# DLRM tower on one core: early row reads moved to ACT's queue, the last two one-hot fields split by halves, transposes placed anew

**Profile.** The page is one execution under the profiler, slowest core; times in us unless marked ns, Lnnn a source line. Parts: engine busy times, 40 slices in busy tenths (PEclk is TensorE's granted clock), DMA queues, the critical chain, the costliest instruction groups (busy, mean ns, idle before and its releaser), DMA issues.

```text
span 549.1 us, 8448 instructions
## 1 busy us (share of the span) xinstructions
PE 490.2 (89%) x3208; PEld 238.2 (43%) x3208; DVE 345.1 (63%) x576; ACT 220.1 (40%) x313; POOL 315.8 (58%) x280
## 2 busy tenths in 40 slices
PE   3999999692999599977999919999999999999986
PEld 1555555351555255534555503345343444444334
DVE  5887676252675477616778005666878787878871
ACT  3222222111122122202221106557878787787862
POOL 4788778777877788777788778887730000000000
PEclk9999999975999799996999965559999999999997
DMA  7586759977469745885532534555756536742000
GB/s 203 175 225 181 191 142 191 193 108 169 130 191 149 221 116 133 170 122 147 148 100 71 100 90 90 132 132 119 151 135 150 124 76 113 124 96 53 2 0 0
DMA packets 64252, 70.89 MB, mean 129 GB/s; under 512 B 10016, under 2 KB 52214, under 8 KB 62388
## 3 DMA queue, kind: packets, MB, share of 16 engines
q1 hardware_dynamic: 55220, 60.76, 46.2%
q0 software_dynamic: 8704, 8.93, 9.2%
q10 hardware_dynamic: 288, 0.66, 0.5%
HBM read 49.53 MB, written 20.79 MB: 128 GB/s over the span
## 4 chain that ended last, share of the span: by engine, by line
PE 76%; DMA 15%; ACT 4%; DVE 3%; SPq 1%; issue 1%; DVEq 0%
PE work L601 37%; PE work L632 23%; DMA table<-tbl 11%; PE hid L651 6%; PE turn L615 3%; ACT onehot L421 3%; PE hid L645 3%; DMA rows_dram<-stage 2%; PE hid L659 1%; PE work L583 1%; DVE onehot L503 1%; PE hid L643 1%; DMA emb<-ids_by_field 1%; DMA moved<-rows_dram 1%; DVE table L486 1%
## 5 line engine op out<-in xcount | busy, mean ns | idle before, releaser
L382 POOL DMA_INDIRECT emb<-tbl,idx x272 | 315.1, 1158 | 88.0 <-issue 82.6
L601 PE MATMUL work<-onehot,parts 125*64 125x512 bf16 x2256 | 258.4, 390 | 27.3 <-DVE onehot L503 27.3
L518 DVE TENSOR_TENSOR onehot<-onehot 128x1024 f32<-128x1024 f32 x120 | 147.0, 1225 | 78.1 <-ACT onehot L421 70.7
L601 PEld LDWEIGHTS work<-onehot,parts 125*64 125x64 bf16 x2256 | 131.1, 113 | 147.0 <-ACT stage L406 28.6
L632 PE MATMUL work<-moved,w_sb 39*128 39x512 f32 x512 | 146.0, 699 | 15.6 <-DMA moved<-rows_dram 11.2
L503 DVE TENSOR_SCALAR onehot<-ids_all,row_of 125x1024 bf16<-125x1024 f16 x384 | 156.8, 479 | 2.0 <-PE work L601 1.9
L421 ACT ACTIVATE onehot<-work 128x1024 f32<-128x1024 f32 x128 | 126.3, 1023 | 53.4 <-PE work L632 52.3
L406 ACT COPY stage<-work 128x512 f32<-128x512 f32 x44 | 25.8, 586 | 197.1 <-PE work L601 193.8
L632 PEld LDWEIGHTS work<-moved,w_sb 39*128 39x128 f32 x512 | 49.1, 208 | 88.1 <-issue 46.5
L486 DVE TENSOR_TENSOR table<-table,parts 125x512 f32<-125x512 f32 (+1 forms) x22 | 16.3, 741 | 82.4 <-ACT parts L395 82.4
L395 ACT CAST parts<-table 125x512 bf16<-125x512 f32 (+1 forms) x22 | 14.5, 659 | 48.1 <-DMA table<-tbl 48.1
(11 more groups left out here) (24 smaller groups left out, 53.1 us busy)
## 6 DMA issues: line engine op xcount, KB each, us to landing
rows_dram<-stage SPq DMA_DIRECT2D x44, 256.0 KB, 2.8
moved<-rows_dram SPq DMA_DIRECT2D x44, 256.0 KB
ids_all<-ids_fp SPq DMA_DIRECT2D x21, 512.0 KB, 5.0
rows_dram<-turned_sb SPq DMA_DIRECT2D x32, 256.0 KB, 3.5
emb<-tbl,idx POOLq DMA_INDIRECT x272, 3.6
table<-tbl SPq DMA_DIRECT2D x14, 224.0 KB
moved<-rows_dram SPq DMA_DIRECT2D x6, 512.0 KB
table<-tbl SPq DMA_DIRECT2D x8, 280.0 KB
```

Source lines behind the costliest of these rows:

```text
L382: nc.gpsimd.indirect_dma_start(emb[:, q % EMB_IN, f, h, :], None, tables[f][:], bass.IndirectOffsetOnAxis(ap=idx[:, 2 * q + h, f:f + 1], a ...
L518: nc.vector.tensor_tensor(whole, first, squares[:, n % SQ_IN, :], ALU.add).then_inc(added, 1)
L601: last = nc.tensor.matmul(work[E * h:E * (h + 1), u % 4, :], parts[:, k % TABLES_IN, part, c * E:(c + 1) * E], onehot[0:ROWS, n % RING, h ...
```

**Starting point.**

| | before |
|---|---|
| time, median of 3 runs | 551.48 us (547.01 to 551.83) |
| profiled execution, its own time | 550.95 us |
| its span | 549.1 us |
| PE busy | 490.2 us (89%) |
| DVE, ACT, POOL busy | 345.1, 220.1, 315.8 us |
| shares of the chain that ended last | PE 76%, DMA 15%, of it table<-tbl 11% |
| one late unit of 60 picking matmuls (L601) | 6.6 us |
| start of the first product (L632) | 326.91 us |

**Computes.**

```python
def _L0_rec_ref(embeds, inner_w):                       # B = 2048 rows in all, 39 fields, E = 64, 128 units
    delta = jnp.einsum('uf,bfe->bue', inner_w, embeds)
    return jnp.sum(delta * delta, axis=-1)

e = jnp.stack([tbl_0[ids[:, 0]], tbl_1[ids[:, 1]], ..., tbl_38[ids[:, 38]]], axis=1)
z = _L0_rec_ref(e, L0_rec_inner_w)
z = z.reshape(z.shape[0], -1)
h = jnp.concatenate([z, dense_ctx], axis=1)
h = jnp.maximum(h @ W_top1 + b_top1, 0.0)               # 144 x 512
h = jnp.maximum(h @ W_top2 + b_top2, 0.0)               # 512 x 256
y = h @ W_top3                                          # 256 x 1
```

**Change tried.**

- The reads of pairs 0 and 1 are issued by ScalarE (`act`) on its own queue, at the units that `EARLY_READS` names: the gathered fields behind units 13 and 23, fields 0 to 15 behind units 32 and 34, fields 16 to 19 behind 39 and 40, and fields 20 and 21 behind 42 and 43, pair 0 first each time. Before, SyncE issued fields 0 to 7, 8 to 15, 16 to 20 and 21 for both pairs at once, and the gathered ones ahead of units 14 and 24.
- A read names its source as one run per field (32 KB), and a read of a single field is cut into 16 runs.
- The order of the last four units is (20, first half), (21, first half), (20, second half), (21, second half).
- Transposes are assigned to other units and slots; the one of pair 4's last field moves from unit 43 to the slots of the products. Pair 7's late read is issued in one slot.

```diff
-TURN_BEHIND_UNIT = {3: (0, 0), 5: (0, 1), 7: (0, 2), 9: (0, 3), 10: (0, 4),
+TURN_BEHIND_UNIT = {2: (0, 0), 4: (0, 1), 7: (0, 2), 9: (0, 3), 10: (0, 4),
                     12: (1, 0), 14: (1, 1), 16: (1, 2), 18: (1, 3), 19: (1, 4),
-                    21: (2, 0), 23: (2, 1), 25: (2, 2), 27: (2, 3), 28: (2, 4),
-                    30: (3, 0), 31: (3, 1), 33: (3, 2), 35: (3, 3), 36: (3, 4),
-                    37: (4, 0), 38: (4, 1), 40: (4, 2), 42: (4, 3), 43: (4, 4)}
-TURN_IN_SLOT = {(0, 0): (5, 0), (0, 4): (5, 1), (1, 0): (5, 2), (1, 4): (5, 3), (1, 5): (5, 4),
-                (2, 1): (6, 0), (2, 5): (6, 1), (3, 1): (6, 2), (3, 5): (6, 3), (3, 6): (6, 4),
-                (4, 2): (7, 0), (4, 6): (7, 1), (5, 2): (7, 2), (5, 6): (7, 3), (5, 7): (7, 4)}
-FIELDS_READ = ((0, 8, 8), (8, 16, 16), (16, 21, 21))
-GATHERED_READ = {7: 0, 12: 1}
+                    21: (2, 0), 23: (2, 1), 25: (2, 2), 28: (2, 3), 29: (2, 4),
+                    30: (3, 0), 32: (3, 1), 33: (3, 2), 35: (3, 3), 36: (3, 4),
+                    37: (4, 0), 39: (4, 1), 41: (4, 2), 43: (4, 3)}
+TURN_IN_SLOT = {(0, 0): (4, 4), (0, 2): (5, 0), (0, 6): (5, 1), (1, 1): (5, 2), (1, 5): (5, 3), (1, 6): (5, 4),
+                (2, 2): (6, 0), (2, 5): (6, 1), (3, 1): (6, 2), (3, 5): (6, 3), (3, 6): (6, 4),
+                (4, 2): (7, 0), (4, 5): (7, 1), (5, 1): (7, 2), (5, 5): (7, 3), (5, 6): (7, 4)}
+EARLY_READS = {13: (0, "gathered"), 23: (1, "gathered"), 32: (0, "head"), 34: (1, "head"),
+               39: (0, "next"), 40: (1, "next"), 42: (0, "last"), 43: (1, "last")}
 LATE = (6, 7)
-LATE_IN_SLOT = {(5, 0): (6, (0, 1, 2, 3, 4)), (6, 0): (7, (0, 1)), (6, 1): (7, (2, 3, 4))}
+LATE_IN_SLOT = {(5, 0): (6, (0, 1, 2, 3, 4)), (6, 0): (7, (0, 1, 2, 3, 4))}
...
+    sequence = [(k, g) for k in range(S - 2) for g in range(2)] + [(S - 2, 0), (S - 1, 0), (S - 2, 1), (S - 1, 1)]
+    unit_at = {kg: u for u, kg in enumerate(sequence)}
+    begins = [sum(blocks[k] for k, g in sequence[:u]) for u in range(UNITS + 1)]
+    HEAD = 16
...
+        def reads_of(gs):
+            whole = sum(len(fields_of(g)) == TURN for g in gs)
+            return (whole > 0) + (whole < len(gs))
+
+        EARLY_DMAS = 2 * (1 + 1 + 2 + reads_of(range(TURNS)))
+
+        def all_kept(engine, units):
+            for u in units:
+                engine.wait_ge(unit_kept[u % STAGES], units_out(u))
+
+        def all_turned(engine, q, gs):
+            for g in gs:
+                i = q * TURNS + g
+                engine.wait_ge(turn_out[i % TURNED_IN], turns_out(i))
+
+        def read_rows(engine, q, f0, f1, done):
+            for h in range(2):
+                to = moved[UP * h + f0:UP * h + f1, q % 2, :, :]
+                of = rows_dram[q, f0:f1, E * h:E * (h + 1), :]
+                if f1 - f0 == 1:
+                    engine.dma_start(to.rearrange("f (a e) b -> f a (e b)", a=HEAD),
+                                     of.rearrange("f (a e) b -> f a (e b)", a=HEAD)).then_inc(done, 16)
+                else:
+                    engine.dma_start(to.rearrange("f e b -> f (e b)"), of.rearrange("f e b -> f (e b)")
+                                     ).then_inc(done, 16)
+
+        def read_groups(engine, q, gs, done):
+            all_turned(engine, q, gs)
+            f0 = S + gs[0] * TURN
+            f1 = f0 + TURN * sum(len(fields_of(g)) == TURN for g in gs)
+            if f1 > f0:
+                read_rows(engine, q, f0, f1, done)
+            if reads_of(gs) > (f1 > f0):
+                read_rows(engine, q, f1, F, done)
...
-            def wait_turned(q, gs):
-                for g in gs:
-                    i = q * TURNS + g
-                    sp.wait_ge(turn_out[i % TURNED_IN], turns_out(i))
-
-            def wait_units(k, g):
-                for u in (2 * k + g, 2 * k + g - 2):
-                    if u >= 0:
-                        sp.wait_ge(unit_kept[u % STAGES], units_out(u))
-
-            def read_rows(q, f0, f1, done):
-                for h in range(2):
-                    sp.dma_start(moved[UP * h + f0:UP * h + f1, q % 2, :, :], rows_dram[q, f0:f1, E * h:E * (h + 1), :]
-                                 ).then_inc(done, 16)
-
-            def read_selected(f0, f1):
-                wait_units(f1 - 1, 0)
-                for q in range(2):
-                    read_rows(q, f0, f1, early_loaded[q])
-
-            def read_gathered(q, gs, done):
-                wait_turned(q, gs)
-                f0 = S + gs[0] * TURN
-                whole = [g for g in gs if len(fields_of(g)) == TURN]
-                f1 = f0 + TURN * len(whole)
-                if whole:
-                    read_rows(q, f0, f1, done)
-                if len(whole) < len(gs):
-                    read_rows(q, f1, F, done)
-
             def load_quarter(q, r):
                 if r == 0:
-                    wait_units(S - 1, q // QH)
+                    all_kept(sp, (UNITS - 1, UNITS - 2) if q >= QH else (UNITS - 3, UNITS - 4))
                     if q not in LATE:
-                        wait_turned(q, range(TURNS))
+                        all_turned(sp, q, range(TURNS))
                 sp.wait_ge(delta_ready, (q - 2) * CHUNKS + (r + 1) * CQ)
                 es = slice(r * E // QUARTERS, (r + 1) * E // QUARTERS)
                 top, cut = (S, 16) if q in LATE else (F, 32)
                 for h in range(2):
                     for f0, f1 in ((0, cut), (cut, top)):
-                        sp.dma_start(moved[UP * h + f0:UP * h + f1, q % 2, es, :],
-                                     rows_dram[q, f0:f1, E * h + es.start:E * h + es.stop, :]
-                                     ).then_inc(loaded[q % 2][r], 16)
+                        sp.dma_start(
+                            moved[UP * h + f0:UP * h + f1, q % 2, es, :].rearrange("f e b -> f (e b)"),
+                            rows_dram[q, f0:f1, E * h + es.start:E * h + es.stop, :].rearrange("f e b -> f (e b)")
+                            ).then_inc(loaded[q % 2][r], 16)
 
...
-            for k in range(S):
-                for f0, f1, at in FIELDS_READ:
-                    if k == at:
-                        read_selected(f0, f1)
-                if k in GATHERED_READ:
-                    read_gathered(GATHERED_READ[k], range(TURNS), early_loaded[GATHERED_READ[k]])
-                for g in range(2):
-                    keep_unit(2 * k + g)
-                    if k == S - 1 and g == 0:
-                        read_selected(FIELDS_READ[-1][1], S)
-                    if 2 * k + g in TURN_BEHIND_UNIT:
-                        keep_turn(*TURN_BEHIND_UNIT[2 * k + g])
-                    if g == 0 and k + TABLES_IN < S:
-                        load_table(k + TABLES_IN)
-                    if g == 0 and k + IDS_IN < S:
-                        load_ids(k + IDS_IN)
-                if k == 1:
+            for u, (k, g) in enumerate(sequence):
+                keep_unit(u)
+                if u in TURN_BEHIND_UNIT:
+                    keep_turn(*TURN_BEHIND_UNIT[u])
+                if g == 0 and k + TABLES_IN < S:
+                    load_table(k + TABLES_IN)
+                if g == 0 and k + IDS_IN < S:
+                    load_ids(k + IDS_IN)
...
-            for k in range(S):
-                if k + 2 < S:
+            for u, (k, g) in enumerate(sequence):
+                if g == 0 and k + 2 < S:
                     split_high(k + 2)
-                move_unit(2 * k)
-                if 2 * k in TURN_BEHIND_UNIT:
-                    move_turn(*TURN_BEHIND_UNIT[2 * k])
-                if k + 2 < S:
+                move_unit(u)
+                if u in TURN_BEHIND_UNIT:
+                    move_turn(*TURN_BEHIND_UNIT[u])
+                if g == 0 and k + 2 < S:
                     split_mid(k + 2)
-                move_unit(2 * k + 1)
-                if 2 * k + 1 in TURN_BEHIND_UNIT:
-                    move_turn(*TURN_BEHIND_UNIT[2 * k + 1])
+                if u in EARLY_READS:
+                    q, what = EARLY_READS[u]
+                    if what == "gathered":
+                        read_groups(act, q, range(TURNS), early_loaded[q])
+                    elif what == "head":
+                        all_kept(act, (unit_at[HEAD - 1, 0], unit_at[HEAD - 2, 0]))
+                        read_rows(act, q, 0, HEAD, early_loaded[q])
+                    elif what == "next":
+                        all_kept(act, (unit_at[S - 3, 0], unit_at[S - 4, 0]))
+                        read_rows(act, q, HEAD, S - 2, early_loaded[q])
+                    else:
+                        all_kept(act, (unit_at[S - 2, 0], unit_at[S - 1, 0]))
+                        for f in (S - 2, S - 1):
+                            read_rows(act, q, f, f + 1, early_loaded[q])
...
-                    reads = len(FIELDS_READ) + 1 + 2
-                    pe.wait_ge(early_loaded[q], 16 * 2 * reads)
+                    pe.wait_ge(early_loaded[q], 16 * EARLY_DMAS)
```

(48 more changed lines are left out.)

**Estimate beforehand.** TensorE was taken to set the pace throughout, picking rows and then computing products. Savings of 22 + 7 + 10 + 7 = 46 us were to bring 551.5 us to 506 us, range 489 to 528.

**Effect.** The kernel now needs 9.1% less time.

| | before | after |
|---|---|---|
| time, median | 551.65 us (547.01 to 552.42) | 500.05 us (498.69 to 502.82) |
| profiled execution, its own time | 550.95 us | 502.82 us |
| its span | 549.1 us | 501.0 us |
| mean granted clock over the span | 0.913 | 0.983 |
| TensorE waits for one-hot blocks (picking line) | 27.3 us, 4 times | 13.4 us, 3 times |

The ratio is 0.9087, 95% interval 0.9024 to 0.9150: about 50 us faster. In these texts L609 and L639 are the picking and the product line of the kernel after (L601 and L632 before).

What follows compares the result with a forecast made beforehand.

Steps and rivals of the forecast that it cites:

- the one on reads that occupy few DMA engines: At the seam: the 12.72 us write queued behind five-field reads in 32 KB runs, taken to occupy few DMA engines.
- With the reads on ACT's queue the tables share the engines instead of standing behind megabytes.: In the picking part: late table loads stood behind reads on SP's queue; moving those reads would shorten 27.3 us of waits.
- 22 us less waiting for one-hot blocks: In the picking part: TensorE's four waits for one-hot blocks, 27.3 us in total, would shrink by 22 us.
- The 7 us counted for picking at a lowered clock: In the picking part: 7 us less picking at a clock lowered after the waits for one-hot blocks.
- 10 us at the seam: Between picking and products: the 11.2 us wait for the last read would fall to 1 to 2 us, 10 us saved.
- The hope put in sixteen pieces: At the seam: the last first half's own read, cut into sixteen pieces, would help shorten the wait to 1 to 2 us.
- 7 us for the clock: In pairs 0 and 1: a clock held across a short seam could save 17 us, of which 7 were counted.
- The 45 us that the two pairs were to need at full clock: Pairs 0 and 1, which took 62 us, would need about 45 us at full clock.
- its thin products may let the clock fall anyway: In pair 0, which has no layers: the clock might fall despite a short seam, so 7 of 17 us were counted.
- The feared way to a slower time: ACT, waiting in order for writes, stops moving units at eight reads: 64 us lost, about 570 us; chance of slower 0.05.

**Why the prediction was right in the time, and where its steps missed.**

The time of 506 us was forecast with a range of 489 to 528; 500.05 us was measured. The three places of the gain were named rightly: the picking part, the seam, and the clock behind the seam. Of the four terms of the sum, one was right, two were too large (the waits for one-hot blocks and the picking) and one, the clock, was too small. So the sum, 46 us against 48.1 between the two spans, is close in part by luck. Of the two reasons given for what the DMA queues do, the one on ACT's queue was wrong; the one on reads that occupy few DMA engines is borne out.

**The main cause.** Two parts of the change make most of the 50 us. The first is the new order of the last units, by way of the clock. With that order alone put back, the kernel took 521.64 us, 21.6 more: TensorE then waited 3.5 us for the last read, in place of 0.4, and the clock stood at 0.50 in pair 0. With TensorE kept busy by useless matmuls over that seam the time fell to 504.75 us, at 1.00. The first product starts no later with the old order (296.54 against 296.94 us), so what it costs lies behind that: pairs 0 and 1 took 63.3 us behind the idle seam and 48.3 behind the busy one. The second part is the reading of fields 0 to 15: with it put back to pieces of eight fields for both pairs, the waits for one-hot blocks went from 13.4 back to 26.5 us and the time to 512.83 to 517.17 us in the three fastest of five executions, 13 to 17 more. The move to ACT's queue, put back alone, cost 13.3 us (513.38 us), but through the same clock as the order, so these figures cannot be added.

**"With the reads on ACT's queue the tables share the engines instead of standing behind megabytes."** This step failed. With all early reads moved back to SyncE's queue, at the same units, the waits for one-hot blocks were 9.0 us, shorter than the 13.4 on ACT's queue and far from the 27.3 of before. What counts is where the reads stand and in what pieces. The longest single wait of before, 10.2 us between 125 and 150 us, stood behind the read of fields 0 to 7 for both pairs; in the new kernel nothing is read there. The other three waits changed less: 3.8, 6.0 and 7.3 us became 4.4, 5.6 and 3.4. In the packet records all these reads move as packets of 32 KB, one for each field and half. The read of fields 0 to 7 for both pairs, about 1 MB, lasted 20.3 us before, with at most eight packets in flight at a time, and the read of fields 0 to 15 for pair 0, as many bytes, lasts 10.7 us in the new kernel, with up to 16. That a table load is late because it shares engines with such a read as long as that lasts fits these records, but no run changed the pieces without the place. The Trainium skill, page "DMA: Bandwidth & Descriptors", section "Issuing engines are not separate DMA queues", says that DMAs started by different engines run on the same 16 DMA engines and interleave; the run on SyncE's queue agrees in that ACT's queue did not shorten the waits (9.0 us on SyncE's, 13.4 on ACT's).

**22 us less waiting for one-hot blocks.** Mis-sized: 13.9 us (27.3 less 13.4). The term assumed that nearly every late table would come in time; three still came late in the new kernel, behind the reads of the gathered fields and of fields 0 to 15, and their loads took 7.91, 11.37 and 13.40 us. The 7 us counted for picking at a lowered clock were too many as well: the same 2256 picking matmuls were busy for 254.6 us in place of 258.4, 3.8 less. Together the prediction had 29 us for this part; the wait for the last read began 19.2 us earlier (296.58 against 315.74 us).

**10 us at the seam.** Right in size: the wait fell from 11.17 to 0.36 us, 10.8 us. The larger part is that the store behind the reads no longer queues: with the old order, but smaller reads ahead of it on the other queue, the store took 2.48 us in place of 12.72 and the wait was 3.5 us. The order gives the rest: the last unit that pair 0 needs now ends two units ahead of the end of the picking. That reads of five fields occupy few DMA engines was right: in the kernel before, they had at most five packets of 32 KB in flight, and five sixteenths of the store's packets began late, up to 320.8 us. With these reads made one field at a time, one packet was in flight, the last sixteenth of the store's packets began from 333.5 us, the store took 23.82 us and the kernel 562.05. The hope put in sixteen pieces failed, as the pieces did not come about: the last read of the new kernel moved as four packets of 32 KB, one after the other, and took 6.32 us for 128 KB. It is nearly hidden because it starts earlier.

**7 us for the clock.** Mis-sized: 18.1 us behind the first product (222.2 less 204.1), 15.3 of it in pairs 0 and 1 (62.0 less 46.7). The 45 us that the two pairs were to need at full clock were near; the error was to count 7 of the 17 us, since "its thin products may let the clock fall anyway". They do not: in the new kernel, and with the old order where useless matmuls kept TensorE busy up to the first product, the same products ran at 1.00. What they did not do in the old kernel is bring it back: from 330 to 368 us TensorE was busy without a gap at 0.50, and only after layer 1 began at 368.8 us did the clock rise:

```profile
364.00:368.00 4.00, 4.00 (x12) 1.26 (x8) 2.45 (x2) 2.63 (x3) 3.24 (x3) 0.50 0.43 105
368.00:372.00 4.00, 4.00 (x12) 1.74 (x10) 2.45 (x2) 2.10 (x4) 3.39 (x3) 0.50 0.49 116
372.00:376.00 4.00, 4.00 (x21) 1.79 (x18) 2.17 (x2) 3.00 (x5) 2.86 (x4) 1.00 0.52 114
```

These are stretches of the kernel before (busy of PE, PEld, DVE, ACT, POOL; PEclk, DMA share, GB/s). The Trainium skill, page "TensorE: Matmul & The Clock Gate", section "What's actually happening", says that the slow clock is the default state and that activity releases it; the run with TensorE kept busy over the seam agrees for holding it (1.00 against 0.50, 16.9 us), but the stretch from 330 to 368 us, busy at 0.50 throughout, does not agree for the release.

Another 2.6 us behind the first product, in the last layers, the prediction did not have. There the mean clock over the last 29 us is 1.00 in place of 0.88, and this did not follow the seam: with fields 0 to 15 read in eights it was 0.88 though the seam was 0.4 us, and with the reads on SyncE's queue 1.00 though the clock fell at the seam.

**What ACT's queue is for.** It does not help the tables, but it starts the last read a little earlier, as SyncE's program has a store ahead of it: 7.0 us before the end of the picking, against 6.0 on SyncE's queue. With the reads on SyncE's queue the seam was 1.8 us, three of four executions had a lower mean clock (0.943 to 0.950), and the time was 513.38 us, although the first product started at 292.02 us, earlier than the 296.94 of the new kernel. Moving to ACT's queue thus costs some 5 us at the start of the products and gains 15.6 us behind it.

**The feared way to a slower time**, ScalarE held up by waits in its own order at the reads, did not show: ScalarE's waits for a store are in no row of the new kernel, and TensorE's rows have no wait for a moved unit.

**What stays open.** Whether the place of the reads or the number of fields in each shortened the table waits more was not tested, and the transposes placed anew were never put back alone. Why the clock was lower in the last layers of some runs is not known, nor why it did not come back between 330 and 368 us in the kernel before.

**What to carry to other kernels.**

Where one stage of TensorE hands over to the next across a wait, price the seam by the clock behind it, not by its length: here 3.5 us of waiting cost 15 us more in the next two pairs. Order the last producers so that what the next stage needs first is done units ahead of the end; if a wait remains, matmuls without a use over it can pay. Look in the trace at how many packets a read has in flight before counting on how it is cut: here reads named as 16 runs moved as one packet. Before moving transfers to another queue, try to move them in time: here the place and the pieces of the reads were worth 13 us of waits for blocks, and the queue none. The queue can still count at the seam: with the reads on SyncE's queue TensorE waited 1.8 us there in place of 0.4, and the kernel was 13 us slower.

**What had not been expected of the hardware.**

- A short seam is enough to lower the clock here. In the profiled executions the wait for the last read was 0.4 us in the new kernel, 1.8 us with the reads on SyncE's queue and 3.5 us with the old order. The mean clock was 0.983 to 0.986 in all four executions of the first, 0.943 to 0.950 in three of four and once 0.980 in the second, and 0.934 to 0.944 in all four of the third.
- At the lower clock TensorE showed no idle time from 330 to 368 us and the clock did not rise; it rose once the matmuls of layer 1 had begun.
- Reads of 640 KB into ten partitions (fields 16 to 20 of both halves, for two pairs) held a store of 256 KB for 12.72 us as four reads of five fields, and for 23.82 us as 20 reads of one field. Both move as packets of 32 KB, with at most five in flight in the one and one in the other.
